# Attention block in float32: the out-projection moved from one turn to two turns behind its batch

**Profile.** One profiled execution on the slowest core, in us unless ns is written; L12 is line 12 of the kernel. 1 busy time (PEld: TensorE's weight loads), 2 busy tenths in 40 slices (PEclk: granted clock), 3 DMA queues, 4 the chain that ended last, 5 costly groups with the idle time before them and its releaser, 6 DMA issues.

```text
span 3597.9 us, 51581 instructions
## 1 busy us (share of the span) xinstructions
PE 3451.4 (96%) x18656; PEld 2374.1 (66%) x18656; DVE 1429.2 (40%) x1739; ACT 1116.7 (31%) x1992; POOL 1846.7 (51%) x795
## 2 busy tenths in 40 slices
PE   6999999999999899999999999999999999999999
PEld 5888888888888655555555555555555555555556
DVE  5333323333232255544444444444444444444431
ACT  3111111111111044533433434334343343433431
POOL 3000000000000089977878768778777777877873
PEclk9999999999999899999999999999999999999999
DMA  6233342333422423334343343443343434334324
GB/s 214 103 132 111 141 145 102 131 111 141 144 102 101 163 85 116 127 127 141 118 145 128 106 152 119 140 146 108 124 142 127 144 119 130 130 118 153 115 92 170
DMA packets 259123, 464.45 MB, mean 129 GB/s; under 512 B 60640, under 2 KB 109920, under 8 KB 257632
## 3 DMA queue, kind: packets, MB, share of 16 engines
q1 hardware_dynamic: 258912, 461.67, 37.3%
HBM read 260.11 MB, written 200.67 MB: 128 GB/s over the span
## 4 chain that ended last, share of the span: by engine, by line
PE 58%; DMA 4%; issue 1%; DVE 1%; SPq 1%; ACT 0%; POOL 0%; DVEq 0%; ACTq 0%; POOLq 0%
PE psum L751 20%; PE psum L764 18%; PE psum L783 9%; PE psum L734 8%; DMA a<-o_parts 2%; PE psum L845 1%; DMA o_parts<-o_lo 1%; PE psum L774 1%; DVE half_max L924 1%; SPq L564 0%; DMA q<-o_parts 0%; ACT p_all L877 0%; SPq L612 0%; DMA k<-k_parts 0%; POOL sums L707 0%
## 5 line engine op out<-in xcount | busy, mean ns | idle before, releaser
L707 POOL TENSOR_TENSOR sums<-sums,p_all 128x1024 f32<-128x1024 f32 x576 | 1352.8, 2384 | 95.3 <-ACT p_all L877 95.1
L924 DVE TENSOR_REDUCE half_max<-psum 128x2 f32<-128x1024 f32 x768 | 939.5, 1225 | 753.5 <-PE psum L734 728.1
L877 ACT ACTIVATE p_all<-psum 128x512 f32<-128x512 f32 x1536 | 793.6, 602 | 1076.8 <-PE psum L751 1074.0
L764 PE MATMUL psum<-p_all,v 128*64 128x512 f32 x3072 | 744.1, 605 | 0.0
L751 PE MATMUL psum<-q,k 64*128 64x512 f32 x4608 | 674.4, 397 | 2.0 <-ACT p_all L877 0.3
L715 POOL TENSOR_TENSOR wp<-sums,wp 128x1536 fp32r<-128x1536 f32 x1 | 3.5, 3466 | 1177.8 <-ACT wp L910 1177.8
L751 PEld LDWEIGHTS psum<-q,k 64*128 64x128 f32 x4608 | 440.2, 190 | 110.3 <-ACT p_all L877 29.8
L783 PE MATMUL psum<-a,wp 128*128 128x512 f32 x1512 | 393.3, 414 | 74.2 <-DMA a<-o_parts 74.2
L734 PEld LDWEIGHTS psum<-k,q 64*128 64x128 f32 x1536 | 243.2, 312 | 319.6 <-DVE half_max L924 199.0
L240 PE MATMUL psum<-xn_hi,w_hi 128*128 128x512 f32 x1128 | 440.8, 391 | 6.9 <-DVE stage L377 6.9
L240 PE MATMUL psum<-xn_hi,w_lo 128*128 128x512 f32 x1128 | 440.0, 390 | 0.0
(11 more groups left out here) (72 smaller groups left out, 2500.7 us busy)
## 6 DMA issues: line engine op xcount, KB each, us to landing
q_parts<-stage SPq DMA_DIRECT2D x192, 256.0 KB, 2.2
k_parts<-stage SPq DMA_DIRECT2D x192, 256.0 KB, 2.3
q<-q_parts SPq DMA_DIRECT2D x48, 1024.0 KB, 6.7
k<-k_parts SPq DMA_DIRECT2D x48, 1024.0 KB, 8.8
a<-o_parts SPq DMA_DIRECT2D x84, 512.0 KB, 6.1
v_rows<-stage SPq DMA_DIRECT2D x128, 192.0 KB, 2.1
v<-v_rows SPq DMA_DIRECT2D x48, 512.0 KB, 3.9
recip_all<-recip_rows SPq DMA_DIRECT2D x96, 256.0 KB, 3.9
```

Of the source, the lines that this page charges most:

```text
L707: pool.tensor_tensor(sums[:, m % 2, i, :], first, p_all[:, i, n, :], ALU.add).then_inc(added, 1)
L764: mm = pe.matmul(heads[part, h, :], v[:, e, t, part], p_all[:, i, (m * MT + t) % EXPS, cols], start=(t == 0), stop=(t == MT - 1))
L877: act.activation(p_all[:, i, (m * MT + t) % EXPS, h * BANK:(h + 1) * BANK], psum[:, SCORE_BANKS[2 * h + i], :], ACT.Exp, scale=SCALE).then ...
L924: dve.tensor_reduce(half_max[:, :, t, h], of, AX.X, ALU.max, negate=True).then_inc(max_done, 1)
```

**Old kernel.**

| | before |
|---|---|
| median of 3 runs | 3598.19 us (3596.39 to 3599.04) |
| the profiled execution: own time, span | 3599.69 us, 3597.9 us |
| mean granted TensorE clock | 0.981 |
| PE busy | 3451.4 us (96%) |
| GpSimd busy | 1846.7 us (51%) |
| VectorE busy | 1429.2 us (40%) |
| ScalarE busy | 1116.7 us (31%) |

**Reference program.**

```python
def conv1x1(Wm):
    y = jnp.einsum('oc,bchw->bohw', Wm, x)      # x: group-normalised, 32 groups
    return y.reshape(B, h, dh, N)
q, k, v = conv1x1(Wq), conv1x1(Wk), conv1x1(Wv)
scores = jnp.einsum('bhdn,bhdm->bhnm', q, k) / sqrt(dh)
attn = softmax(scores, axis=-1)
out = jnp.einsum('bhnm,bhdm->bhdn', attn, v).reshape(B, C, H, W)
result = x_in + jnp.einsum('oc,bchw->bohw', Wp, out)
```

**Patch.** The constant that says how many turns the out-projection runs behind becomes `SHIFT = 2`, `LAG` is KT + 2 in place of KT + 1, and `where` follows. The operand tiles of a half are now loaded in turns j = 1 and j = 4 of a batch, for use from turns 2 and 5; before, they were loaded in turns 0 and 3, for use from 1 and 4. All six loads stand ahead of the maxima and the store of the head; before, four stood there, and two behind the store, with a wait for that store. The new wait `o_out >= full - 32` asks for the stores up to the head pair of two turns before. Since the lag is one turn longer, four groups are left behind the loop, not two; they use score banks 0 to 3, and the banks of the last projection and its waits are changed to fit.

```diff
-    LAG = KT + 1
+    SHIFT = 2
+    LAG = KT + SHIFT
-    EARLY = 4
-        LAST_BANKS = (1, 2, 3, 4, 5, 6, 0, 7, 1, 2, 3, 4)
+        LAST_BANKS = (4, 5, 6, 0, 1, 2, 3, 7, 4, 5, 6, 0)
...
-                n = 2 * (j - 1) + s
+                n = 2 * (j - SHIFT) + s
                 return (b - 1, n // KT, n % KT) if n >= 0 else (b - 2, 1, n + KT)
...
-            def load_a(used, b, half, kt, to=a_of, loaded=a_in, stored=None):
-
-                if used is not None:
-                    wait(sp, kt_done, used * KT + kt + 1)
-                if stored is not None:
-                    sp.wait_ge(o_out, stored)
-                sp.dma_start(f32(to[kt]), o_dram[:, bass.ds(b * C + kt * P, P), half * BANK:(half + 1) * BANK]
-                             .rearrange("s p n -> p s n")).then_inc(loaded[kt], 16)
+            def load_a(used, b, half, kt):
+
+                wait(sp, kt_done, used * KT + kt + 1)
+                sp.dma_start(f32(a_of[kt]), o_dram[:, bass.ds(b * C + kt * P, P), half * BANK:(half + 1) * BANK]
+                             .rearrange("s p n -> p s n")).then_inc(a_in[kt], 16)
...
-                begins = j in (0, 3) and at_least(p, LAG - 1)
-                source = (b - 1, j // 3)
-                used = (p - LAG) * 2 + 1
+                begins = j in (SHIFT - 1, SHIFT + KT // 2 - 1) and at_least(p, LAG - 1)
                 if begins:
-                    for kt in range(EARLY):
-                        load_a(used, *source, kt)
+                    sp.wait_ge(o_out, full - 32)
+                    for kt in range(KT):
+                        load_a((p - LAG) * 2 + 1, b - 1, 0 if j < SHIFT else 1, kt)
                 if not (known(p) and p == NP - 1):
                     maxima(p + 1, m + 1)
                 if at_least(p, 1):
                     store_head(p - 1)
-                if begins:
-                    for kt in range(EARLY, KT):
-                        load_a(used, *source, kt, stored=full if kt == EARLY else None)
...
+            store_group(NP, 0, *where(B, 0, 0))
+            load_x(NP + 1, 0, *where(B, 1, 0))
             gather_totals(NP - 1)
             spread_recip(NP - 1)
+            store_group(NP, 1, *where(B, 0, 1))
+            load_x(NP + 1, 1, *where(B, 1, 1))
...
             for s in range(2):
-                store_group(NP, s, *where(B, 0, s))
+                store_group(NP + 1, s, *where(B, 1, s))
...
             pe.wait_ge(y_done, TAIL)
-            output(small, TAIL % KT, PRODUCTS, TAIL // KT + 1)
-            pe.wait_ge(y_done, TAIL + 1)
+            for n in range(2):
+                output(psum[:, n, :], (TAIL + n) % KT, PRODUCTS, TAIL // KT + 1)
             add_up(NP - 1, NP - 1)
-            output(psum[:, 0, :], (TAIL + 1) % KT, PRODUCTS, TAIL // KT + 1)
+            for n in range(2, 4):
+                output(psum[:, n, :], (TAIL + n) % KT, PRODUCTS, TAIL // KT + 1)
...
             all_pairs(dve, pair)
-            add_x(TAIL, 0, NP - LAG + 1)
-            add_x(TAIL + 1, 1, NP - LAG + 1, psum[:, 0, :])
+            for n in range(3):
+                add_x(TAIL + n, n % 2, NP - LAG + 1 + n // 2, psum[:, n, :])
             reciprocals(NP - 1)
+            add_x(TAIL + 3, 1, NP - LAG + 2, psum[:, 3, :])
```

More of the change, by code:

```diff
@@ L681, in _ @@
             for s in range(2):
-                sp.wait_ge(y_out[s], 16 * (NP - LAG + 1))
+                sp.wait_ge(y_out[s], 16 * (NP - LAG + 2))
             sp.wait_ge(y_last_out, 16 * len(LAST))
@@ L853, in _ @@
                     pe.wait_ge(un_done, NP)
+                elif LAST_BANKS[n] < 3:
+                    pe.wait_ge(y_done, TAIL + LAST_BANKS[n] + 1)
                 output_last(n, PRODUCTS[:-3])
@@ L857, in _ @@
             for n in range(KT, 2 * KT):
-                if LAST_BANKS[n] == 0:
-                    pe.wait_ge(y_done, TAIL + 2)
+                if LAST_BANKS[n] == 3:
+                    pe.wait_ge(y_done, TAIL + 4)
                 elif LAST_BANKS[n] == 7:
```

**After the run.** New time over old: 0.9696, so faster.

| | before | after |
|---|---|---|
| median | 3597.29 us (4 runs) | 3488.09 us (4 runs) |
| profiled execution, span | 3597.9 us | 3487.4 us |
| granted clock, mean | 0.981 | 0.993 |

The ratio after to before is 0.9696 (95% interval 0.9679 to 0.9713): the kernel is 109.2 us faster, 3.0%.

A forecast was written before the change was run, and what follows sets the result against it. The prediction took TensorE, busy 96% of the span, to bound the kernel. Its terms, 74 + 24 + 4.5 = 103 us off 3598, gave 3495 us, with a range from 3484 to 3522 us.

The forecast's parts named there:

- three terms: Whole kernel: 74 us of vanished waits, 24 us of slow clock behind them, 4.5 us in the tail.
- the slow clock: TensorE after each operand wait: 1.00 + 0.74 us of full-speed work lost, 14 times, 24 us to be gained.
- All 14 waits vanish: 74 us: Out-projection in the loop: all 14 TensorE waits for its operand go, 74.2 us of idle time.
- Six loads at once fit before the first use: Operand loads in mid-turn: 3 MB take about 15 us at 211 GB/s, issued some 20 us before first use.
- The feared new wait: Loop: six loads delay row maxima and stores, 6 to 8 us per half batch; about 3608 us, slower at 0.015.
- The tail gives about 4.5 us: Behind the loop: two more output groups cover idle 2.0 and 0.8 us and the slow clock behind the first.

**Why the prediction was right.**

The prediction was 3495 us (3484 to 3522); the kernel took 3488.09 us, against 3597.29 us before. It named the right cause; one of its three terms, the slow clock, was sized a fifth too small.

**Main cause.** Fourteen times, TensorE waited for the last two of six operand tiles of the out-projection, 74.2 us of idle time in all, and each time it came back at half clock: the next six matmuls took 2.9 us, where 1.38 us do at full clock. The change removed all 14 waits, and with them 105 us of the 110.5 us between the two spans. Both loads waited for a store of the latest head pair; SyncE issues in program order, and that store stood behind the wait for the row maxima at the end of the turn. In the kernel before, GpSimd had the data ready at 3430.6 us, the maxima went out at 3433.5, the store of the data at 3436.4 and the loads at 3440.1:

```profile
3428.25 2.36 POOL L695 TENSOR_TENSOR o_lo<-o,o_hi 128x1024 fp32r<-128x1024 f32 x1
```

```profile
3433.50 1.17 SPq L564 DMA_DIRECT2D top<-neg_max  x2
```

The cause is the place of the loads and of that store in SyncE's program: with the longer lag alone, and the loads left in their place and waiting for the store as before, the kernel still had 14 waits of 72.9 us and took 3594.38 us against 3598.34; with the old lag and the store moved ahead of the row maxima 4.9 us of waits were left and it took 3498.78 us against 3597.33. The longer lag serves to make the early issue allowed, since none of the six tiles then needs a store of the same turn.

**"All 14 waits vanish: 74 us."** They did: no wait of the output matmuls on their operand is left in the trace. The term was a little small, since the idle time in such a row is counted from a modelled end of the last matmul. Twelve matmuls before a wait are shown as 3.02 us long, but in a kernel with 24 filler matmuls (L785) put into each wait, behind the same twelve, whose TensorE timeline is below, the first filler began 2.86 us after the first of the twelve. That is 0.16 us a wait, 2.2 us in all. The Trainium skill, Perfetto Trace Analysis, section Identifying the Most-Contended Engine, says that the busy share of matmuls is not a good measure of how close a kernel is to roofline, because pipelined instructions look smaller in the trace. These rows differ from it in direction: they look larger, with 3.02 us of busy time shown for 2.86 us of progress.

```profile
2544.30 3.02 PE L787 MATMUL psum<-a,wp 128*128 128x512 f32 x12
2547.16 5.60 PE L785 MATMUL psum<-a,wp 128*128 128x512 f32 x24
2552.60 1.86 PE L787 MATMUL psum<-a,wp 128*128 128x512 f32 x6
```

**"Each wait leaves a slow clock behind, 24 us in all."** The cause was right; this is the term that was mis-sized, 24 us where the rows add up to 30.5, and it accounts for most of the 6 us by which the forecast gain fell short (103 us against 109.2). It took one wait, the last, and multiplied it by 14. That one was among the cheapest: the clock was at 0.50 (1.2 GHz) for 3 us behind it, and soon at 1.00 (2.4 GHz) again, as it had been before the wait. Behind another wait of the kernel before it stayed at 0.50 for 4 us and was still below 1.00 in the next 2 (window, us, PE busy, granted clock, DMA share, GB/s):

```profile
2566.10:2568.10 2.00, 1.99 (x5) 0.50 1.02 400
2568.10:2570.10 2.00, 2.00 (x7) 0.50 1.02 418
2570.10:2572.10 2.00, 2.00 (x14) 0.61 0.98 398
```

and TensorE's timeline there:

```profile
2566.11 3.04 PE L783 MATMUL psum<-a,wp 128*128 128x512 f32 x6 [5.55 <-DMA a<-o_parts]
2569.08 0.82 PE L734 MATMUL psum<-k,q 64*128 64x512 f32 x2
2569.70 1.48 PE L751 MATMUL psum<-q,k 64*128 64x512 f32 x6
2570.98 0.63 PE L751 MATMUL psum<-top,ones_r 64*128 64x512 f32 x2
2571.41 0.96 PE L751 MATMUL psum<-q,k 64*128 64x512 f32 x6
```

From the arrival of the operand the 16 matmuls of the first four rows take 5.30 us (2571.41 less 2566.11), at full clock 2.76 us (1.38 for the six of `output`, then 0.46 + 0.69 + 0.23 us, between starts in dense stretches). Over all 14 waits the same 16 matmuls take 4.28 to 5.30 us, 69.2 us in sum, where 14 x 2.76 = 38.6 us would do: 30.5 us lost, 2.2 us a wait. The turns agree: from one set of column sums to the next, those with a wait are 105.7 us longer in all than they would be at the length of the others, 29.3 us more than the 76.4 us of the waits. A run confirms the cause: when 24 useless matmuls filled each wait, the clock stayed at 1.00 and the kernel took 3574.48 us against 3597.33, 22.9 us less, though the operand came no earlier. The fill took 14 x 5.44 = 76.2 us, and with what was left of the waits the 14 turns there are 83.2 us longer than the others, in place of the 76.4 us of the waits. So the clock was worth 22.9 + 83.2 - 76.4 = 29.7 us by that run, 23 to 35 by its interval. The Trainium skill, TensorE: Matmul & The Clock Gate, section HAM oscillation — how this bites in real kernels, describes the pattern: a wait on a DMA drops the clock, the next work starts slow, and half of the time spent slow is lost. This trace agrees: 4 us at 0.50 and 2 us at 0.61 lose 2.0 + 0.8 = 2.8 us, where the timeline shows 5.30 - 2.76 = 2.5 us lost.

**"Six loads at once fit before the first use."** They did. The six were issued 17 us ahead (some 20 were reckoned), each landed at most 10.2 us after its issue, and the row maxima, issued behind them, were not late: TensorE has no wait for them. The feared new wait didn't come.

**"The tail gives about 4.5 us."** The tail, the work behind the loop, gave 5.0: 2.0 us of waiting for the sums, 0.8 us for the last operand, and the slow clock behind the first. With the longer lag alone, where only the tail could gain, the median fell by 4.0 us (0.999, 0.998 to 0.9999), which fits.

**Two waits a batch count each for itself.** Each batch has two waits, one for each half of the positions. When only the loads for the second half were moved ahead, and no longer waited for the store, 57.7 us went for seven waits, 8.2 us each; these were the longer ones, with 5.7 us of idle time each against 4.9 for the others. By the rows they cost 5.7 + 0.16 + 2.2 = 8.0 us each. That experiment had been expected to give 51 to 53 us, from an average over all 14. In a sum by kinds, each kind wants its own row.

The three terms, mended, are 76.4 + 30.5 + 5.0 = 112 us; the spans of the two traces differ by 110.5 us and the medians by 109.2 us.

**What to carry to other kernels.**

When the engine that bounds a kernel waits for a DMA, follow that DMA back in the queue of its issuer: what it stands behind may be later than anything it depends on, and a new order can be worth as much as a deeper pipeline. Price such a wait of TensorE at its idle time plus the slow stretch behind it, here 2.2 us on top of 5.5, and measure that stretch at more than one place. And give a load only the semaphore value that its data needs, and a place to match: the last two loads for the second half of each batch stood behind a store that had nothing to do with them and waited for it, at a cost of 57.7 us.

**What was not expected of the hardware.**

Adding 336 matmuls of no use made the kernel 22.9 us faster, since they kept the clock at 1.00 through a wait that lasted as long as before.

Six loads in one burst (3 MB), in place of four and then two, made a load's median landing later by 1.7 us only (7.8 against 6.1).

In the tail, the load of the residual input of the last batch came later than before: it was issued 13.0 us after the first matmul of the last projection, against 7.5. VectorE waited for it, then caught up with TensorE only at the seventh of the twelve last additions, where it waited for TensorE again for 0.30 us (3.43 us at each one after it):

```profile
3459.68 3.68 DVE L976 TENSOR_TENSOR p_all<-psum,p_all 128x512 f32<-128x512 f32 x6 [7.90 <-DMA p_all<-in_x]
3463.66 0.69 DVE L976 TENSOR_TENSOR p_all<-psum,p_all 128x512 f32<-128x512 f32 x1 [0.30 <-PE psum L843]
```

It cost nothing here: TensorE has no wait in its tail, and the last five additions wait for TensorE as they did before.
